# Router logits with the high and low gate weights side by side in one product

## What was changed

The high and low gate weights lie side by side in one tile, 18 columns for each chunk of features. One product takes the high part of the tokens by all 18 columns, and one takes the low part by the 9 high columns and adds to the first 9 sums. Each tile of tokens then has two sums in PSUM, and VectorE copies the second to SBUF and adds the first to it before `top` goes on from SBUF.

```diff
-        wg_hi, wg_lo = (sb(k, [P, KC, NG], F16) for k in ("gates_hi", "gates_lo"))
+        wg_p = sb("gates_pair", [P, KC, 2, NG], F16)
+        logits = sb("logits", [P, GT, NG])
...
-        PRE = 64
-        ROUTE_TOP, ROUTE_RANK = 8, 7
+        PRE = 128
+        ROUTE_TOP, ROUTE_RANK = 9, 7
...
-                        logit = [bR[:, 16 * t:16 * t + EXPERTS] for t in range(GT)]
+                        parts = bR[:, 0:32 * GT].rearrange("p (t n) -> p t n", t=GT)
+                        nc.vector.tensor_copy(logits[:], parts[:, :, NG:2 * NG]).then_inc(s_lgs, 1)
+                        dve.wait_ge(s_lgs, n)
+                        alone(dve, "dve")
+                        step(nc.vector.tensor_tensor(logits[:], parts[:, :, 0:NG], logits[:], ALU.add), s_r1, n, 1, ROUTE_TOP)
+                        alone(dve, "dve")
+                        logit = [logits[:, t, 0:EXPERTS] for t in range(GT)]
...
-                        nc.vector.tensor_scalar(dd[:, 1, :], bR[:, 0:16 * GT].rearrange("p (t n) -> p t n", t=GT)[:, :, EXPERTS],
-                                                -1.0, None, ALU.mult).then_inc(s_dd, 1)
+                        nc.vector.tensor_scalar(dd[:, 1, :], logits[:, :, EXPERTS], -1.0, None, ALU.mult).then_inc(s_dd, 1)
...
-                                last = products(bR[:, 16 * t:16 * t + NG], [p[:, kc, t * P:(t + 1) * P] for p in xn2T],
-                                                [wg_hi[:, kc, :], wg_lo[:, kc, :]], kc == 0, kc == KC - 1)
+                                nc.tensor.matmul(bR[:, 32 * t:32 * t + 2 * NG], xn2T[0][:, kc, t * P:(t + 1) * P],
+                                                 wg_p[:, kc].rearrange("p h n -> p (h n)"), start=kc == 0, stop=False)
+                                last = nc.tensor.matmul(bR[:, 32 * t:32 * t + NG], xn2T[1][:, kc, t * P:(t + 1) * P],
+                                                        wg_p[:, kc, 0, :], start=False, stop=kc == KC - 1)
```

More of the change, by code:

```diff
@@ L351, in build_program @@
             "logits", "selected", "exponents", "exps", "prefix", "idx_ready"))
-        s_r1, s_r2 = sem("top_step"), sem("rank_step")
+        s_r1, s_r2, s_lgs = sem("top_step"), sem("rank_step"), sem("logits_low")
         s_zero, s_ids, s_scat, s_idxfree = sem("lists_zeroed"), sem("ids_ready"), sem("scattered"), sem("idx_free")
@@ L601, in split_out @@
                 act.wait_ge(s_sc, 2)
-                split(wg_f[:], wg_hi[:].rearrange("p c n -> p (c n)"), GATES)
+                split(wg_f[:].rearrange("p (c n) -> p c n", c=KC), wg_p[:, :, 0, :], GATES)
                 act.wait_ge(s_wlo, SPLIT_QKV)
@@ L791, in out_lows @@
             def out_lows():
-                low(wg_f[:], (wg_hi[:].rearrange("p c n -> p (c n)"), wg_lo[:].rearrange("p c n -> p (c n)")), GATES)
+                low(wg_f[:].rearrange("p (c n) -> p c n", c=KC), (wg_p[:, :, 0, :], wg_p[:, :, 1, :]), GATES)
                 low(wo_src, wo_p, OUT)
@@ L898, in body @@
                         alone(dve, "dve")
-                        logit = [bR[:, 16 * t:16 * t + EXPERTS] for t in range(GT)]
+                        parts = bR[:, 0:32 * GT].rearrange("p (t n) -> p t n", t=GT)
[5 more added lines that the diff above has]
+                        logit = [logits[:, t, 0:EXPERTS] for t in range(GT)]
                         for t in range(GT):
                             last = nc.vector.max(top8[:, t, :], logit[t])
-                        step(last, s_r1, n, 1, ROUTE_TOP)
+                        step(last, s_r1, n, 2, ROUTE_TOP)
                         alone(dve, "dve")
@@ L905, in body @@
                             last = nc.vector.max_index(top8_i[:, t, :], top8[:, t, :], logit[t])
-                        step(last, s_r1, n, 2, ROUTE_TOP)
+                        step(last, s_r1, n, 3, ROUTE_TOP)
                         nc.vector.tensor_tensor(dd[:, 0, :], top8[:, :, 1], top8[:, :, 0], ALU.subtract)
-                        nc.vector.tensor_scalar(dd[:, 1, :], bR[:, 0:16 * GT].rearrange("p (t n) -> p t n", t=GT)[:, :, EXPERTS],
-                                                -1.0, None, ALU.mult).then_inc(s_dd, 1)
-                        step(nc.vector.tensor_copy(top_f[:], top8_i[:, :, 0:TOP_K]), s_r1, n, 3, ROUTE_TOP)
+                        nc.vector.tensor_scalar(dd[:, 1, :], logits[:, :, EXPERTS], -1.0, None, ALU.mult).then_inc(s_dd, 1)
+                        step(nc.vector.tensor_copy(top_f[:], top8_i[:, :, 0:TOP_K]), s_r1, n, 4, ROUTE_TOP)
                         for c in range(TOP_K):
@@ L914, in body @@
                                                            top_f[:, :, c:c + 1].to_broadcast([P, GT, EXPERTS]), ALU.is_equal)
-                        step(last, s_r1, n, 4, ROUTE_TOP)
+                        step(last, s_r1, n, 5, ROUTE_TOP)
                         nc.vector.tensor_tensor(sel[:], oh[0][:], oh[1][:], ALU.add).then_inc(s_sel, 1)
                         dve.wait_ge(s_ee, n)
-                        step(nc.vector.tensor_scalar(de[:], ee[:], 1.0, None, ALU.add), s_r1, n, 5, ROUTE_TOP)
-                        step(nc.vector.reciprocal(re[:], de[:]), s_r1, n, 6, ROUTE_TOP)
+                        step(nc.vector.tensor_scalar(de[:], ee[:], 1.0, None, ALU.add), s_r1, n, 6, ROUTE_TOP)
+                        step(nc.vector.reciprocal(re[:], de[:]), s_r1, n, 7, ROUTE_TOP)
                         nc.vector.tensor_copy(w12[:, 0, :], re[:, 0, :])
-                        step(nc.vector.tensor_tensor(w12[:, 1, :], re[:, 0, :], ee[:, 0, :], ALU.mult), s_r1, n, 7, ROUTE_TOP)
-                        step(nc.vector.tensor_scalar(sig[:, cols], re[:, 1, :], d_inv[:], None, ALU.mult), s_r1, n, 8, ROUTE_TOP)
+                        step(nc.vector.tensor_tensor(w12[:, 1, :], re[:, 0, :], ee[:, 0, :], ALU.mult), s_r1, n, 8, ROUTE_TOP)
+                        step(nc.vector.tensor_scalar(sig[:, cols], re[:, 1, :], d_inv[:], None, ALU.mult), s_r1, n, 9, ROUTE_TOP)
                     if name == "rank":
```

## What the kernel has to compute

```python
logits = x @ router_weight.T                      # 8 experts
probs = jax.nn.softmax(logits.astype(jnp.float32), axis=-1)
top_v, top_i = jax.lax.top_k(probs, TOP_K)        # 2 of 8
top_v = top_v / top_v.sum(axis=-1, keepdims=True)
...
out = out + jax.nn.sigmoid(x @ shared_gate_w.T) * shared
```

## Baseline

| | |
|---|---|
| time, median of 3 | 1746.83 us (1745.92 to 1753.82) |
| profiled execution | 1752.23 us, span 1750.1 us |
| TensorE (PE) busy | 1539.2 us, 88% of the span |
| VectorE (DVE) busy | 1066.3 us, 61% |
| ScalarE (ACT) busy | 673.9 us, 39% |
| the chain that ended last | PE 60%, DVE 15%, DMA 13%, issue 6% |
| router products | 3 x 128, mean 167 to 168 ns of one |

### Its profile

The page is one execution under the profiler, slowest core; times in us unless marked ns, Lnnn a source line. Parts: engine busy times, 40 slices in busy tenths (PEclk is TensorE's granted clock), DMA queues, the critical chain, the costliest instruction groups (busy, mean ns, idle before and its releaser), DMA issues.

```text
span 1750.1 us, 31886 instructions
## 1 busy us (share of the span) xinstructions
PE 1539.2 (88%) x11161; PEld 1000.7 (57%) x11162; DVE 1066.3 (61%) x1892; ACT 673.9 (39%) x1072; POOL 581.8 (33%) x534
## 2 busy tenths in 40 slices
PE   2533999999999999999999999999999999999920
PEld 1212667667566666566666666766666665666610
DVE  6767776676676686487577576643455544443436
ACT  3124533533443533443453443333444444333314
POOL 2232224224233233232332322410343444444327
PEclk8766999999999999999999999999999999999965
DMA  8002101102101201201210211152456555655566
GB/s 360 1 0 72 34 29 59 61 30 73 39 26 61 62 25 48 69 28 41 78 30 17 79 55 40 62 185 75 69 127 131 126 132 115 130 128 108 121 178 230
DMA packets 71295, 145.88 MB, mean 83 GB/s; under 512 B 17936, under 2 KB 17936, under 8 KB 69648
## 3 DMA queue, kind: packets, MB, share of 16 engines
q1 hardware_dynamic: 52416, 103.13, 18.2%
q0 software_dynamic: 18768, 41.24, 12.0%
HBM read 91.32 MB, written 53.02 MB: 82 GB/s over the span
## 4 chain that ended last, share of the span: by engine, by line
PE 60%; DVE 15%; DMA 13%; issue 6%; POOL 2%; ACT 2%; POOLq 0%; DVEq 0%; ACTq 0%; SPq 0%
PE bank L1022 16%; PE bank L1024 15%; PE bank L1023 15%; DMA ffn_rows<-work,tok 12%; PE bank L1442 3%; PE bank L1443 3%; PE bank L1444 3%; DVE work L854 2%; DVE work L837 2%; PE bank L1031 2%; DVE work L742 1%; PE bank L1452 1%; DVE expert_w L760 1%; DVE expert_w L729 1%; DVE expert_max L944 1%
## 5 line engine op out<-in xcount | busy, mean ns | idle before, releaser
L1022 PE MATMUL bank<-work,expert_w 128*128 128x256 f16 (+1 forms) x1792 | 534.2, 298 | 33.7 <-ACT expert_w L648 17.4
L1023 PE MATMUL bank<-work,expert_w 128*128 128x256 f16 (+1 forms) x1792 | 534.1, 298 | 0.0
L1024 PE MATMUL bank<-work,expert_w 128*128 128x256 f16 (+1 forms) x1792 | 533.8, 298 | 0.0
L1442 PE MATMUL bank<-expert_w,work 128*128 (+1 forms) x781 | 259.6, 332 | 3.6 <-DVE work L1393 2.4
L1443 PE MATMUL bank<-expert_w,work 128*128 (+1 forms) x781 | 259.2, 332 | 0.0
L1444 PE MATMUL bank<-expert_w,work 128*128 (+1 forms) x781 | 259.2, 332 | 0.0
L1022 PEld LDWEIGHTS bank<-work,expert_w 128*128 128x128 f16 x1792 | 176.4, 98 | 114.0 <-issue 20.2
L1023 PEld LDWEIGHTS bank<-work,expert_w 128*128 128x128 f16 x1792 | 176.4, 98 | 77.9 <-issue 4.6
L1024 PEld LDWEIGHTS bank<-work,expert_w 128*128 128x128 f16 x1792 | 176.4, 98 | 64.2 <-issue 4.8
L1285 POOL DMA_INDIRECT ffn_rows<-work,tok x71 | 120.4, 1695 | 257.1 <-DVE work L1399 119.0
L688 ACT ACTIVATE expert_w<-bank,w_inv 128x256 f32<-128x256 f32 x176 | 82.5, 469 | 191.1 <-PE bank L1024 191.0
(11 more groups left out here) (187 smaller groups left out, 2416.1 us busy)
## 6 DMA issues: line engine op xcount, KB each, us to landing
expert_w<-w_gate_up_in SPq DMA_DIRECT2D x32, 352.0 KB, 3.1
work<-w_gate_up_in SPq DMA_DIRECT2D x8, 1408.0 KB, 6.9
work<-x_in SPq DMA_DIRECT2D x8, 1024.0 KB, 7.5
x_rows<-work SPq DMA_DIRECT2D x8, 1024.0 KB, 4.3
xn_rows<-work SPq DMA_DIRECT2D x8, 1024.0 KB, 4.4
ffn_rows<-expert_w SPq DMA_DIRECT2D x32, 256.0 KB, 2.1
expert_w<-ffn_rows SPq DMA_DIRECT2D x8, 1024.0 KB, 6.7
expert_w<-w_down_main_in SPq DMA_DIRECT2D x16, 256.0 KB, 2.6
```

What stands on the lines that cost most here:

```text
L1022: nc.tensor.matmul(bank, left[0], right[0], start=first, stop=False)
L1023: nc.tensor.matmul(bank, left[0], right[1], start=False, stop=False)
L1024: return nc.tensor.matmul(bank, left[1], right[0], start=False, stop=last)
L1442: nc.tensor.matmul(bank, left[0], right[0], start=first, stop=False)
```

## On the chip

Run time stayed within half a per cent, up by 0.34%.

The change made the kernel slower by a third of a per cent: the median is 1754.79 us (1748.54 to 1762.06, 19 runs) where the kernel before has 1748.27 us (1745.14 to 1753.82, 19 runs) in the same comparison, a ratio of 1.0034 with a 95% interval of 1.0021 to 1.0047, or about 6 us. The profiled execution has 1756.18 us and a span of 1754.1 us.

The account below looks back on a forecast made before the run. TensorE was taken as busy nearly all the time but held up by VectorE's routing; 3.2 us of products saved and 3.2 us of operations added net about zero, giving 1746.3 us, range 1743.0 to 1750.5 us.

Parts of the forecast that it names:

- The 16 products taken out save 16 x 25 ns = 0.40 us a group: TensorE's router products, 16 of 48 a group removed over 8 groups: 0.40 us a group saved, 3.2 us in all.
- The routing on VectorE sets TensorE's wait, and an earlier start and a longer routing nearly cancel: Groups 1 to 7: chain starts 0.40 us earlier, routing takes it back, net about zero; TensorE's wait there was 0.24 us.
- VectorE's copy and addition cost 0.40 us a group, priced at 0.20 us each: Ahead of the maxima on VectorE: two dependent small operations, 0.20 us apart, add 0.40 us a group, 3.2 us in all.
- The time is the products saved plus VectorE's operations, and nothing else: Whole kernel: 3.2 us saved on TensorE against 3.2 us added on VectorE, net about zero, 1746.3 us forecast.
- The time stays within 0.5% of the time before: Whole kernel: time within 0.5% of the kernel before, chance 0.95; faster by more 0.02, slower by more 0.03.

## Review

### Why the prediction was wrong

The change made the kernel slower by about 6 us, where no change was forecast. The main cause is the length of TensorE's code; VectorE's two added operations have a smaller part. The change takes 32 instructions out of each group, 64 from each round of the loop; a 16 KB fetch of instructions then starts beside a 1 MB store of normalized rows instead of 4.4 us ahead of it. In four traces of kernels with the shorter code (the change three times, its products without VectorE's added operations once) the load of the next x, which waits for that store, starts 10.6 to 12.0 us after it in group 2; in all seven traces with the long code it starts after 4.9 to 5.4 us. With 16 useless products put back into each group, in a place where TensorE waits anyway, the changed kernel took 1749.01 us in place of 1754.35 us, level with the kernel before (ratio 1.0003, 0.9987 to 1.0018, which leaves room for up to 3 us from VectorE). By the means of the 12 runs of each it is 4.1 us, so the size is less sure than the direction.

- *The 16 products taken out save 16 x 25 ns = 0.40 us a group: right for the products themselves.* The 32 products take 0.81 us, where the 48 took 1.21 us, and a product of 18 columns takes no more than one of 9. What reached the distance between groups was less: with the products changed and VectorE as before it shrank by 0.1 to 0.3 us. Why not by 0.40 us is open.
- *The routing on VectorE sets TensorE's wait, and an earlier start and a longer routing nearly cancel: the mechanism was right, the balance too good.* From the start of the router products to the hidden tile's operation in group 1 it is 4.1 us after the change where it was 4.5 us, and the wait behind the routing became 1.07 us where it was 0.24 us.
- *VectorE's copy and addition cost 0.40 us a group, priced at 0.20 us each: too small.* They cost 0.67 us between the hidden tile and the maxima, 0.35 us for the one that adds and what waits for it, and 0.15 us more opened inside the routing, 0.8 us in all. With them alone groups came 0.6 to 0.8 us further apart (135.2 to 135.3 us, from 134.4 to 134.7 us) and the kernel took 1.0032 of the time before. With the shorter products beside them the net was 0.2 to 0.4 us a group in the groups without a stall, about 2 us in seven, where zero was forecast.
- *The time is the products saved plus VectorE's operations, and nothing else: this was the step that failed.* The range ended at 1750.5 us and the kernel took 1754.79 us. The sum put at nothing what fewer instructions do to the code fetches. With the products alone changed that term stands by itself: the groups came 0.1 to 0.3 us closer together, and the kernel was still slower than the kernel before (ratio 1.0022). In the changed kernel, as many instructions put back took 5.3 us off.
- *The time stays within 0.5% of the time before: right*, with 1.0034.

Where the 5 us lie can be read in part. From the router products of group 2 to those of group 3, across the end of the first round, it is 139.8 to 143.8 us in the four traces with the short code, and 137.9 to 139.1 us in the five with the long code that have no semaphore increments, 3.0 us less in the mean. The stall at the end of that round was 5.6, 3.1, 7.0 and 4.8 us in the four traces with the short code, and 2.5 to 2.9 us in those five, 2.5 us less in the mean. At the end of the second round the load of x is late too (8.6 to 9.3 us behind the store, not 4.7 us), but the stall is 2.9 to 3.3 us against 2.6 to 3.1 us: a late load does not always make it long. Behind the stall of the first round TensorE ran at 0.51 of its clock, which is the lower of its two levels, for some 3 us in both kernels. These are windows of the changed kernel behind its stall and behind the 2.5 us wait in group 7, and then of the kernel before at the same two places (stretch, its length, busy of five engines, granted clock, DMA share, GB/s):

```profile
447.80:450.80 3.00, 2.98 (x8) 1.04 (x9) 0.00 (x0) 0.00 (x0) 0.00 (x0) 0.51 0.07 25
1074.40:1079.00 4.60, 4.56 (x14) 1.73 (x15) 2.74 (x6) 0.78 (x2) 0.00 (x0) 0.63 0.14 43
```

```profile
442.00:445.30 3.30, 3.27 (x8) 1.16 (x9) 0.00 (x0) 0.00 (x0) 0.00 (x0) 0.52 0.70 214
1067.00:1072.00 5.00, 4.75 (x22) 2.15 (x23) 3.31 (x8) 1.43 (x3) 0.00 (x0) 1.00 0.14 39
```

In group 7 VectorE waited longer for loads of expert weights in two of the four traces with the short code; TensorE's longest wait for VectorE was 2.5, 1.3, 2.7 and 1.5 us with the short code, and 1.1 to 1.3 us with the long one. Behind the 2.5 us wait its clock fell (0.63 in the window), behind the 1.1 us wait of the kernel before it stayed whole (1.00). By how much each of these stalls enters the median is open, as they differ between executions. Also only argued, not shown, is how the fetch holds the store back. The runs show that the place of the fetch, the late landing and the time go together and come back together. The store ends in a tail of about 27 GB/s where it moved at over 300 GB/s, which fits one of the 16 DMA engines being late; what happens inside that engine they don't show. Last, the change with spare products also has its groups 0.1 us closer than the change (134.75 to 134.76 against 134.83 to 134.85 us), 0.6 us of the 5.3 us, which I can't explain.

### What to carry to other kernels

- In an unrolled kernel, instructions are a load on the DMA queues too. Where an edit changes the number of an engine's instructions, look in the trace for where its code fetches fall before and after, and for a large transfer beside them; a small gain or loss may be nothing else. Putting back as many instructions in a place where the engine waits tells the two apart.
- Two small dependent operations on the engine that the others wait for cost more here (0.67 to 0.8 us) than the 16 narrow products (0.40 us) that they replaced on the busiest engine.
- Price an added dependent operation by a neighbour of the same size that also reads PSUM and hands over by a semaphore, not by the smallest pair at hand: 0.20 us against 0.33 to 0.35 us here. Which of the three (size, PSUM, semaphore) makes the difference was not separated.

### What the runs showed of the hardware that was not expected

- One 16 KB instruction fetch beside a 1 MB store goes with a landing after 10.2 to 11.6 us instead of 4.6 to 5.1 us, although the fetch is a sixty-fourth of its bytes.
- The jump at the end of a loop round costs TensorE 2.4 to 3.4 us with nothing to wait for, and 3.1 to 7.0 us at the end of the first round when the load of x was late. The Trainium skill, "Runtime: NRT & Kernel Launch", section "Instruction fetch mechanics", says that a taken branch to code outside the window held stalls until the fetch is done, and that crossing a block is otherwise mostly hidden. The trace agrees on the branch; the other half holds for TensorE, which shows no stall at the other fetches, but not for the transfers beside it.
- 32 semaphore increments in a row held TensorE for 2.9 us, some 90 ns each, while a product of 9 or 18 columns with its weight load took 25 ns.
